# A new order of all engines in a two-layer kernel, with a third of four shared PSUM banks open to the layers' fronts

**Trace summary.** The page is one execution under the profiler, slowest core; times in us unless marked ns, Lnnn a source line. Parts: engine busy times, 40 slices in busy tenths (PEclk is TensorE's granted clock), DMA queues, the critical chain, the costliest instruction groups (busy, mean ns, idle before and its releaser), DMA issues. The chain is left out here.

```text
span 792.5 us, 12977 instructions
## 1 busy us (share of the span) xinstructions
PE 740.3 (93%) x3956; PEld 645.8 (81%) x3956; DVE 581.9 (73%) x784; ACT 527.6 (67%) x1320; POOL 519.7 (66%) x343
## 2 busy tenths in 40 slices
...
GB/s 272 105 161 185 121 152 141 159 213 121 187 106 120 143 124 28 227 67 120 83 144 147 121 94 213 107 151 24 134 27 81 94 146 28 27 86 50 1 2 27
DMA packets 35902, 89.92 MB, mean 113 GB/s; under 512 B 4530, under 2 KB 9962, under 8 KB 35834
## 3 DMA queue, kind: packets, MB, share of 16 engines
...
## 5 line engine op out<-in xcount | busy, mean ns | idle before, releaser
L1356 POOL TENSOR_TENSOR bu<-du,Bb 128x1020 f32<-128x1020 f32 (+1 forms) x128 | 300.7, 2361 | 61.2 <-DVE hs L1019 60.6
L1019 DVE TENSOR_TENSOR_SCAN hs<-dA,bu 128x512 f32<-128x512 f32 x256 | 301.4, 1209 | 16.9 <-ACT dA L1229 9.2
L1229 ACT ACTIVATE dA<-dt,negA 128x255 f32<-128x255 f32 x512 | 219.9, 464 | 57.5 <-DVE hs L1019 53.2
L617 PE MATMUL fr<-xn,ring 128*128 128x256 f32 x992 | 222.0, 380 | 0.8 <-DVE h L956 0.8
L617 PEld LDWEIGHTS fr<-xn,ring 128*128 128x128 f32 x992 | 186.5, 190 | 26.0 <-DVE h L956 1.2
L1035 DVE SCALAR_TENSOR_TENSOR yacc<-fr,ct,yacc 128x512 f32<-128x512 f32 x210 | 147.8, 739 | 36.7 <-PE fr L620 36.2
L620 PE MATMUL fr<-cst,hs 128*128 128x128 f32 x1024 | 143.1, 283 | 25.1 <-DVE hs L1019 13.4
L620 PEld LDWEIGHTS fr<-cst,hs 128*128 128x128 f32 x1024 | 121.6, 146 | 43.6 <-issue 17.7
L1284 POOL TENSOR_TENSOR h<-h,sig 128x256 f32<-128x256 f32 x40 | 28.9, 730 | 130.7 <-ACT sig L1073 130.7
L617 PE MATMUL acc<-h,down_sb 128*128 128x256 f32 x320 | 74.7, 379 | 0.1
L617 PEld LDWEIGHTS acc<-h,down_sb 128*128 128x128 f32 x320 | 59.2, 190 | 7.5 <-issue 0.3
(11 more groups left out here) (120 smaller groups left out, 907.2 us busy)
## 6 DMA issues: line engine op xcount, KB each, us to landing
...
```

The source lines that it names most:

```text
L617: return nc.tensor.matmul(out, w, x, start=start, stop=stop, skip_group_check=True)
L1019: V.tensor_tensor_scan(hs[:, K % NHS, cols], dA[p % 2][:, :], bu[:, K % NBU, cols], 0.0, ALU.mult, ALU.add).then_inc(s_scan, 1)
L1229: m = A(dA[p % 2][:, d * tb + 1:(d + 1) * tb], dt[:, j, 1:tb], ACT.Exp, scale=negA[:, j, n:n + 1])
L1356: TT(b, du[:, jg * JG:(jg + 1) * JG, lo:tb], Bb[:, n:n + 1, lo:tb].to_broadcast([P, JG, tb - lo]), ALU.mult).then_inc(s_bu, 1)
```

**Old kernel.**

| what | before |
|---|---|
| median of 3 runs | 792.68 us (790.41 to 793.86) |
| the profiled execution's own time | 794.33 us |
| its span | 792.5 us |
| PE (TensorE matmul) busy | 740.3 us, 93% |
| PEld (weight load) busy | 645.8 us, 81% |
| DVE (VectorE) busy | 581.9 us, 73% |
| ACT (ScalarE) busy | 527.6 us, 67% |
| POOL (GpSimd) busy | 519.7 us, 66% |
| mean granted TensorE clock | 0.976 |

**Reference program.**

```python
x = hidden_states                                    # (1, 1024, 512)
xn = layernorm(x)
x = x + L0_attn(xn) + L0_ffn(xn)                     # layer 0
xn = layernorm(x)
x = x + L1_attn(xn) + L1_ffn(xn)                     # layer 1
# L0_attn: a gated FFN of width 1248 (gu, down) and six power terms (updelta, tay)
# L0_ffn:  a base projection (base), plus 8 low-rank experts mixed by sparsemax (router, lora, experts)
# L1_attn: proj = xn @ W_in.T (winx: the x half, g: the gate half); a causal convolution and silu of x;
#          wx, dt = softplus(... @ W_dt.T) (dx); then a state space of 1024 channels x 16 states
def step(state, inp):
    dt_t, B_t, C_t, u_t = inp
    state = state * exp(dt_t[..., None] * A) + (dt_t * u_t)[..., None] * B_t[:, None, :]
    return state, einsum("bdn,bn->bd", state, C_t)
#          y = (ys + u * D) * silu(gate); y @ W_out.T (wout)
# L1_ffn:  x @ w.T + b + 2 * x @ (lora_a @ lora_b) (ffn1)
```

**Change tried.** The orders of all four engines.

Steps other than `tp`, `ya` and `yt` (the layers' fronts) may hold three of the four shared banks at a time, where two were allowed. The four order tables were made anew with that. No step is added or dropped, and no step's code differs. Shown are TensorE's tables for c = 1 (its end), c = 2 and c = 3 (its beginning), and VectorE's table for c = 2 (its end).

```diff
@@ TENSOR_ORDER: c = 1 (end), c = 2, c = 3 (beginning)
...
-    tp:43/1 tay:3++ tp:44/0 tp:45/1 gu:3++/3 tp:46/0 tp:47/1 down:1++ down:2++ tp:48/0 tp:49/1 gu:4++/3 tp:50/0
-    tp:51/1 gu:5++/2 gu:6++/0 tp:52/1 tp:53/2 tp:54/3 down:3++ tp:55/1 gu:7++/2 tp:56/0 tp:57/1 gu:8++/3 tp:58/0
-    tp:59/1 down:4++ tp:60/0 tp:61/1 down:5++ gu:9++/0
-    """,
-    """
-    tp:62-/1 tp:63-/2 g:0/3 yt:2-/1 yt:3-/2 down:6+ tp:0/1 tp:1/2 tp:2/3 down:7+ tp:3/0 tp:4/1 tp:5/2 g:1/3
-    dx:2/0 tp:6/1 tp:7/2 down:8+ dx:3/1 tp:8/2 tp:9/3 down:9+ tp:10/2 tp:11/3 ffn1- mean1+/0 tp:12/2 tp:13/3
-    wout:0- var1+ tp:14/1 tp:15/2 tp:16/3 wout:1- winx:0+/0 winx:1+/1 winx:2+/0 tp:17/2 tp:18/3 winx:3+/1
-    tp:19/2 tp:20/3 wout:2- tp:21/2 tp:22/3 wout:3- tp:23/2 tp:24/3 tp:25/2 tp:26/3 tp:27/2 tp:28/3 tp:29/2
-    tp:30/3 tp:31/2 yt:0/3 g:2/0 yt:1/2 tp:32/3 tp:33/2 tp:34/1 tp:35/0 g:3/3 tp:36/1 tp:37/3 g:0+/2 tp:38/0
-    tp:39/1 tp:40/3 tp:41/2 wx+/0 g:1+/1 rms+ tp:42/2 tp:43/3 tp:44/2 tp:45/3 tp:46/1 ct+/0 dx:0+/2 dx:1+/0
-    tp:47/1 tp:48/3 tp:49/1 dx:2+/1 tp:50/2 tp:51/3 tp:52/2 tp:53/3 tp:54/2 dx:3+/0 tp:55/2 tp:56/3 tp:57/2
-    tp:58/2 tp:59/3 tp:60/2 tp:61/3 tp:62/2 tp:63/3 yt:2/2 yt:3/3 g:2+/1
-    """,
-    """
-    tp:0/2 tp:1/3 ffn1- yo:1/0 tp:2/1 tp:3/2 tp:4/3 wout:0- tp:5/1 ya:3 tp:6/2 ya:5 tp:7/1 tp:8/3 wout:1- tp:9/1
-    tp:10/2 tp:11/3 ya:7 tp:12/1 ya:9 tp:13/2 wout:2- tp:14/1 tp:15/2 tp:16/3 ya:11 ya:13 tp:17/1 wout:3-
...
+    tay:0++ tp:25/0 tp:26/1 tp:27/2 tay:1++ gu:0++/0 tp:28/1 tp:29/2 gu:1++/3 tp:30/0 tp:31/1 gu:2++/2 yt:0/0
+    yt:1/1 tp:32/3 tay:2++ tp:33/0 tp:34/1 tp:35/2 wx+/3 tp:36/0 tp:37/1 gu:3++/2 rms+ tp:38/0 tp:39/1 tay:3++
+    gu:4++/0 ct+/1 tp:40/3 down:0++ dx:0+/1 tp:41/3 down:1++ tp:42/2 tp:43/3 down:2++ tp:44/2 dx:1+/1 tp:45/0
+    tp:46/3 tp:47/2 tp:48/0 tp:49/3 gu:5++/2 gu:6++/0 tp:50/1 tp:51/2 tp:52/3 down:3++ gu:7++/1 gu:8++/0 tp:53/2
+    tp:54/3 down:4++ tp:55/2 tp:56/3 down:5++ tp:57/2 tp:58/3 tp:59/1 gu:9++/2 tp:60/0 tp:61/1 g:0+/3
+    """,
+    """
+    tp:62-/0 tp:63-/1 down:6+ yt:2-/0 yt:3-/1 down:7+ tp:0/0 tp:1/1 g:1/2 dx:2/0 dx:3/1 tp:2/2 tp:3/3 down:8+
+    down:9+ tp:4/2 tp:5/3 tp:6/2 tp:7/3 ffn1- mean1+/0 tp:8/2 tp:9/3 wout:0- tp:10/1 tp:11/2 tp:12/3 wout:1-
+    var1+ tp:13/1 tp:14/2 tp:15/3 wout:2- tp:16/1 winx:0+/0 winx:1+/1 winx:2+/0 winx:3+/2 tp:17/1 tp:18/3
+    wout:3- tp:19/1 tp:20/3 tp:21/1 tp:22/3 tp:23/1 tp:24/3 tp:25/1 g:2/3 tp:26/0 tp:27/1 tp:28/3 tp:29/0 g:3/0
+    tp:30/1 tp:31/2 yt:0/0 yt:1/1 g:0+/0 tp:32/1 tp:33/2 tp:34/3 tp:35/1 g:1+/2 tp:36/0 tp:37/1 wx+/3 tp:38/0
+    tp:39/1 g:2+/2 rms+ tp:40/0 tp:41/1 ct+/0 dx:0+/1 dx:1+/0 tp:42/3 tp:43/3 tp:44/3 dx:2+/1 tp:45/3 tp:46/3
+    tp:47/3 tp:48/3 dx:3+/0 tp:49/3 tp:50/3 tp:51/3 tp:52/3 tp:53/3 tp:54/3 tp:55/3 tp:56/3 tp:57/3 tp:58/3
+    tp:59/1 tp:60/3 tp:61/1 tp:62/3 tp:63/1 yt:2/3 yt:3/1 g:3+/0
+    """,
+    """
+    ffn1- tp:0/0 tp:1/1 tp:2/2 tp:3/3 wout:0- tp:4/0 tp:5/1 tp:6/2 tp:7/3 yo:1/0 ya:3 wout:1- tp:8/1 tp:9/2
+    tp:10/3 ya:5 ya:7 tp:11/1 tp:12/2 ya:9 tp:13/3 ya:11 tp:14/1 tp:15/2 ya:13 wout:2- tp:16/1 tp:17/2 tp:18/3
+    ya:15 tp:19/1 ya:17 tp:20/2 tp:21/1 ya:19 wout:3- tp:22/1 tp:23/2 tp:24/3 ya:21 ffn1 tp:25/1 tp:26/2 tp:27/3
...
@@ VECTOR_ORDER: c = 2 (end), c = 3 (beginning)
...
-    st:46 sc:48 sc:49 st:47 sc:50 st:48 st:49 dt_c:0+ sc:51 sc:52 sc:53 st:50 st:51 sc:54 st:52 st:53 sc:55
-    dt_c:1+ sc:56 st:54 sc:57 st:55 st:56 sc:58 st:57 sc:59 sc:60 st:58 sc:61 st:59 sc:62 st:60 st:61 sc:63
-    st:62 st:63 dt_c:2+ fin:2
-    """,
-    """
-    sc:0 fin:3- sc:1 sc:2 sc:3 g:2 sc:4 sc:5 sc:6 dt_c:3 sc:7 sc:8 st:2 st:4 sc:9 sc:10 sc:11 sc:12 st:6 sc:13
...
+    sc:39 sc:40 st:38 st:39 sc:41 st:40 st:41 rms+ sc:42 sc:43 sc:44 st:42 st:43 sc:45 sc:46 dt_c:0+ st:44 sc:47
+    sc:48 st:45 sc:49 sc:50 st:46 sc:51 st:47 dt_c:1+ sc:52 st:48 sc:53 st:49 st:50 sc:54 st:51 sc:55 sc:56
+    st:52 sc:57 sc:58 st:53 sc:59 st:54 sc:60 st:55 sc:61 st:56 sc:62 st:57 dt_c:2+ sc:63 st:58 st:59 st:60
+    st:61 st:62 st:63 dt_c:3+ fin:2 fin:3
+    """,
+    """
+    sc:0 sc:1 g:2 g:3 sc:2 sc:3 sc:4 sc:5 sc:6 sc:7 st:2 sc:8 st:4 sc:9 st:6 sc:10 sc:11 sc:12 sc:13 st:8 sc:14
...
@@ GPSIMD_ORDER: c = 3
-    fin:2- fin:3- bu:3 bu:4 bu:5 dt_c:3 g:2 bu:6 bu:7 bu:8 bu:9 bu:10 e0:1 bu:11 c0:1 bu:12 bu:13 bu:14 bu:15
-    bu:16 bu:17 bu:18 bu:19 bu:20 fin:0 bu:21 fin:1 bu:22 bu:23 bu:24 bu:25 bu:26 bu:27 bu:28 bu:29 bu:30 g:3
-    bu:31 fin:2 fin:3
+    fin:3- dt_c:3 g:2 e0:1 bu:3 bu:4 g:3 c0:1 bu:5 bu:6 bu:7 bu:8 bu:9 bu:10 bu:11 bu:12 bu:13 bu:14 bu:15 bu:16
+    bu:17 bu:18 bu:19 bu:20 fin:0 fin:1 bu:21 bu:22 bu:23 bu:24 bu:25 bu:26 bu:27 bu:28 bu:29 bu:30 bu:31 fin:2
+    fin:3
```

More of the change, by code:

```diff
@@ L73 @@
     """
-    ab:0+/0 mean0+/1 ab:1+/0 ab:2+/2 ab:3+/3 var0+ ab:4+/0 base+ router+/0 updelta+/1 lora+/0 experts+ gu:0+/2
-    loraout+ mean0++/0 tay:0+ down:0+ tay:1+ gu:1+/1 gu:2+/2 down:1+ gu:3+/1 down:2+ gu:4+/1 down:3+ gu:5+/1
-    down:4+ gu:6+/1 down:5+ gu:7+/1 down:6+ gu:8+/1 gu:9+/2 down:7+ down:8+ tay:2+ var0++ tay:3+ down:9+
+    ab:0+/0 mean0+/1 ab:1+/0 ab:2+/2 ab:3+/3 var0+ ab:4+/0 router+/0 updelta+/1 lora+/0 experts+ base+ mean0++/0
+    loraout+ tay:0+ tay:1+ gu:0+/1 gu:1+/2 down:0+ gu:2+/1 down:1+ gu:3+/1 down:2+ gu:4+/1 down:3+ tay:2+
+    down:4+ tay:3+ gu:5+/1 gu:6+/2 down:5+ gu:7+/1 down:6+ gu:8+/1 gu:9+/2 down:7+ down:8+ var0++ down:9+
     router++/0 updelta++/1 mean1+/0 lora++/2 experts++ gu:0++/3 gu:1++/1 var1+ gu:2++/2
@@ L80 @@
     mean0++/0 winx:0/1 winx:1/2 winx:2/1 winx:3/2 gu:3+/3 gu:4+/1 base+ tay:0+ wx/2 tay:1+ rms tay:2+ ct/2
[L81 to L89, removed]
@@ L90 @@
-    tp:54/2 tp:55/1 gu:9++/3 tp:56/0 tp:57/1
-    """,
-    """
[L93 to L96, removed]
@@ L97 @@
-    lora++/1 tp:22/0 tp:23/2 experts++ winx:3+/3 tp:24/0 tp:25/2 tay:0++ tp:26/0 tp:27/2 g:3/3 loraout++ tp:28/0
-    tp:29/1 gu:0++/2 tp:30/0 tp:31/1 gu:1++/3 yt:0/0 yt:1/1 tp:32/2 tay:1++ tp:33/0 tp:34/1 tp:35/2 wx+/3
-    tp:36/0 tp:37/1 gu:2++/2 rms+ tp:38/0 tp:39/1 down:0++ tp:40/0 tp:41/1 ct+/2 dx:0+/3 dx:1+/2 tay:2++ tp:42/0
-    tp:43/1 tay:3++ tp:44/0 tp:45/1 gu:3++/3 tp:46/0 tp:47/1 down:1++ down:2++ tp:48/0 tp:49/1 gu:4++/3 tp:50/0
-    tp:51/1 gu:5++/2 gu:6++/0 tp:52/1 tp:53/2 tp:54/3 down:3++ tp:55/1 gu:7++/2 tp:56/0 tp:57/1 gu:8++/3 tp:58/0
@@ L121 @@
-    ya:51 tp:54/3 tp:55/0 ya:53 tp:56/0 tp:57/2 tp:58/3 tp:59/0 ya:55 ya:57 ya:59 tp:60/0 tp:61/2 tp:62/3
-    tp:63/2 ya:61 yt:2/0 ya:63 wout:2 wout:3
+    tay:3+ dx:0/2 down:0+ down:1+ dx:1/3 loraout+ gu:5+/1 g:0/2 down:2+ down:3+ gu:6+/1 gu:7+/2 tp:0/1 tp:1/3
+    down:4+ tp:2/1 gu:8+/3 gu:9+/1 tp:3/2 down:5+ tp:4/2 down:6+ tp:5/2 var0++ down:7+ tp:6/2 tp:7/1 tp:8/3
+    down:8+ tp:9/1 tp:10/2 tp:11/3 down:9+ router++/0 updelta++/1 lora++/0 experts++ tp:12/2 g:1/3 dx:2/1 dx:3/0
+    mean1+/2 base++ tp:13/3 tay:0++ tp:14/3 tp:15/1 var1+ tay:1++ tp:16/1 tp:17/2 tp:18/3 tay:2++ tp:19/1
@@ new lines @@
+    tp:20/0 tp:21/2 winx:0+/3 tp:22/0 tp:23/1 winx:1+/2 tp:24/0 tp:25/1 tp:26/3 tay:3++ tp:27/0 gu:0++/1 tp:28/0
+    tp:29/2 gu:1++/3 tp:30/0 tp:31/1 gu:2++/2 yt:0/0 yt:1/1 tp:32/3 loraout++ tp:33/0 g:2/1 tp:34/0 tp:35/2
+    tp:36/3 tp:37/1 winx:2+/0 winx:3+/1 tp:38/0 tp:39/2 tp:40/3 tp:41/0 g:3/2 gu:3++/0 tp:42/2 tp:43/3 down:0++
+    down:1++ gu:4++/2 gu:5++/0 gu:6++/1 gu:7++/2 tp:44/3 tp:45/3 tp:46/3 down:2++ tp:47/3 down:3++ gu:8++/0
+    wx+/1 tp:48/3 down:4++ rms+ tp:49/3 down:5++ ct+/1 dx:0+/2 dx:1+/1 gu:9++/0 tp:50/3 down:6++ tp:51/3
@@ new lines @@
+    down:7++ g:0+/0 tp:52/2 tp:53/3 tp:54/0 down:8++ tp:55/0 tp:56/1 tp:57/2 tp:58/3 down:9++ tp:59/0 g:1+/1
+    dx:2+/0 tp:60/2
+    """,
+    """
+    mean0++/3 dx:3/1 tp:61-/2 tp:62-/2 var0++ tp:63-/2 yt:2-/2 yt:3-/3 g:2/2 tp:0/0 router++/3 updelta++/2
+    mean1+/0 tp:1/3 ffn1- tp:2/1 tp:3/2 g:3/3 lora++/1 experts++ tp:4/2 tp:5/3 wout:0- tp:6/1 tp:7/2 tp:8/3
+    var1+ wout:1- tp:9/0 tp:10/1 winx:0+/2 winx:1+/0 tp:11/1 tp:12/2 tp:13/3 wout:2- tp:14/0 tp:15/1 winx:2+/2
+    tp:16/0 tp:17/1 winx:3+/3 tp:18/0 tp:19/1 wout:3- tp:20/0 tp:21/1 base++ loraout++ tp:22/0 tp:23/1 tp:24/2
@@ new lines @@
+    ya:15 tp:19/1 ya:17 tp:20/2 tp:21/1 ya:19 wout:3- tp:22/1 tp:23/2 tp:24/3 ya:21 ffn1 tp:25/1 tp:26/2 tp:27/3
+    ya:23 tp:28/1 tp:29/2 ya:25 tp:30/3 tp:31/1 ya:27 ya:29 yt:0/2 tp:32/1 tp:33/3 ya:31 tp:34/1 tp:35/2 yo:3/3
+    ya:35 tp:36/0 tp:37/1 wout:0 wout:1 tp:38/0 tp:39/1 tp:40/2 ya:37 tp:41/0 tp:42/1 ya:39 tp:43/0 tp:44/2
+    ya:41 tp:45/0 ya:43 tp:46/1 tp:47/0 ya:45 ya:47 tp:48/0 tp:49/1 ya:49 tp:50/0 tp:51/1 ya:51 tp:52/0 tp:53/1
+    ya:53 tp:54/0 tp:55/1 ya:55 tp:56/0 tp:57/1 ya:57 tp:58/0 tp:59/1 ya:59 tp:60/0 tp:61/1 ya:61 tp:62/0
@@ L123 @@
+    tp:63/1 yt:2/0 ya:63 wout:2 wout:3
     """,
@@ L126 @@
     """
-    xsum0+ mean0+ sqsum0+ ab:1+ ab:2+ var0+ ab:3+ ab:4+ router+ power+ experts+ xsum0++ gu:0+ gu:1+ gu:2+ gu:3+
+    xsum0+ mean0+ sqsum0+ ab:1+ ab:2+ ab:3+ ab:4+ var0+ router+ power+ experts+ xsum0++ gu:0+ gu:1+ gu:2+ gu:3+
```

(45 more changed lines are left out.)

121 lines of the change are left out of this document (58 added, 63 removed).

**Forecast.** TensorE was taken to bound the kernel until 580 us and in the last stage, the scan chain from 580 to 680 us; 792.7 + 5.7 - 3.8 - 4 - 3 = 787.6, about 788 us, range 777 to 801 us.

**After the run.** The edit cost 2.3% of the run time.

The kernel with the new order takes 810.7 us (median of 4 runs, 810.13 to 811.47) against 793.19 us before (4 runs): a ratio of 1.0226, 95% interval 1.0204 to 1.0249, slower by 17.5 us.

A forecast was written before the change was run, and what follows sets the result against it.

The forecast's parts named there:

- four moves around chunk 2's scan: The forecast's sum of terms: +5.7 us for moved steps, -3.8 us for chunk 3's last g, -4 us hand-over, -3 us waits and clock.
- Until 580 us TensorE sets the pace.: Before chunk 2's scan: TensorE is busy for 158.97 of 160 us and then for all of 20, so it bounds the kernel.
- One g and one down now come ahead of chunk 2's first tp: +5.7 us.: Steps of chunks 2 and 3 move into the stretch TensorE bounds, from one where it idles: 5.7 us added.
- Half of VectorE's hole of 8 us at the hand-over closes: -4 us.: From 560 to 580 us VectorE, busy 11.99 of 20 us, is starved; front steps finished earlier return an estimated 4 us.
- Fewer waits and less low clock in chunk 2's scan: -3 us.: In chunk 2's scan, fewer bank waits and less time at a low clock may return some 3 us, an estimate.
- The last g of chunk 3 leaves the last stage: -3.8 us.: This g goes from the last stage, which TensorE fills, into chunk 2's scan, where there is room: 3.8 us saved.
- The slow way that was named: Chunk 2's tp 42 to 58 all use bank 3, 14 waiting some 1 us each for adds; hole left open: about 803 us.

**Why the prediction was wrong.**

It forecast 788 us, faster by 0.6%, from a sum of four moves around chunk 2's scan. The kernel took 810.7 us, slower by 2.26%.

The main cause lies ahead of chunk 2's scan, where the prediction counted only work that is moved and took no term for time that the new order loses. Up to chunk 2's first tp TensorE loses 31.0 us to idle time and low clock, where it lost 18.4 before. The new order up to there with the old one behind it took 808.6 us (+2.03%); the old order up to there with the new one behind it took 795.8 us (+0.40%). With the old order up to 440 us, at tp 28 of the 64 of chunk 1's scan, it was 799.2 us (+0.79%), so by difference about 1.5% are made ahead of that point. The largest share in the trace is 10.4 us between chunk 0's tp 42 and chunk 1's first tp (12.1 us lost against 1.7). The late start of chunk 2's scan is then carried to the end: its first piece comes 17.7 us later than before, the last piece of chunk 3 15.2 us later.

The other part, chunks 2 and 3, is what the four moves were about. Tried nearly alone, it cost 0.40%, where the sum has a gain of 0.6%.

Point by point:

- "Until 580 us TensorE sets the pace." This fits the old order, and it misled: it was read as if TensorE would be full there in any order, so that only moved work could count. This is the step that failed. Between chunk 0's tp 42 and tp 63 the new order lost 8.0 us of TensorE's time to idle time and low clock, where the old one lost 1.7. From 300 to 350 us TensorE's busy time fell by 2.2 us and its mean clock from 1.00 to 0.93; VectorE's busy time fell from 49.1 to 26.3 us, in part because the new order has 65.1 us of TensorE work between these two steps instead of 41.1.
- "One g and one down now come ahead of chunk 2's first tp: +5.7 us." The g was misread. The old order has g 0 of chunk 2 ahead of that tp as well; only down 7 moved. By the count of records TensorE's work ahead of that tp is 508.1 us against 506.3, so the term is 1.8 us.
- "Half of VectorE's hole of 8 us at the hand-over closes: -4 us." It did not close. From 560 to 580 us VectorE was busy for 12.0 of 20 us before; after, with chunk 2 some 18 us later, it is 10.9 of 20 from 580 to 600 us.
- "Fewer waits and less low clock in chunk 2's scan: -3 us." TensorE's idle time and low clock there went from 45.5 to 47.7 us.
- "The last g of chunk 3 leaves the last stage: -3.8 us." The size fits what chunk 3 shows: its scan begins 18.8 us late and ends 15.2 us late. This may be chance: ffn1 of chunk 2 was moved ahead of chunk 3's first tp as well, and this g was not tried alone.
- The slow way that was named, chunk 2's tp 42 to 58 on one bank, was the wrong place. The scans are 22.2 us behind at piece 42 and 16.2 at piece 63, and with two banks for tp there, and a g moved out of the way, the kernel took 814.2 us, no less. The 803 us given for it is not the sum of its terms either: 14 such waits of 1 us and the 4 us of the hole left open, on top of 787.6, make 805.6 us.

What makes the stall in chunk 0's second half was told apart by two runs. In the new order four gu steps stand in a row there, on three banks, and the tp behind them share one. With only TensorE's order changed, front steps kept to two banks and tp on the other two, the kernel took 819.0 us, slower, with TensorE waiting 9.7 us in one go for GpSimd's h, the gated product that a down step needs. With the same TensorE order, two of GpSimd's h steps moved ahead of a convolution, an input of the scan (bu 28) behind csilu 2 (the end of the silu that follows the convolution), and ScalarE's csilu 3 behind two exp steps, it took 805.1 us. So in this stretch the row of four gu that the third bank allowed filled a stall, and did not make it; the stall goes away when the orders of GpSimd and ScalarE, made anew in the same change, are changed here too. Their part alone, with the row of gu kept, was not tried, nor one of the two engines without the other. Against the new order as it was, this repair brought 5.6 us of the 17.5.

The old start alone (up to 114 us) brought 5.3 us, to 805.4 us. Together with the repair above and a change at the hand-over to chunk 1 it was 803.4 us (+1.50%), so the gains do not add. What holds the rest is not settled: it is 12 us by that run's ratio, and 7 us by its trace, where chunk 3's last piece comes 7.3 us late. In that trace chunk 0's scan ends 0.3 us late and chunk 1's begins 6.8 us late, so most of what stays comes up between them; TensorE has 3.5 us more work ahead of chunk 1's first tp than in the old order, as much as one g step, and lost 2.9 us from tp 63 to that tp, where the old one lost nothing. This was not tried alone.
